# The passage between two transformer layers in other orders: FFN rows, token halves and down weights

## The edit

The last round's list puts TQ1, H0 and H1 ahead of O3, and TQ2 and TP are issued by TensorE behind FP instead of behind X10. Of each half, ScalarE normalises two tiles and VectorE the other two, with a semaphore for each engine. The statistics of the second half move on VectorE from before X00 to behind X10. One part of the decay masks moves behind GT on ScalarE, and the first exponential from before X01 to before KA00. The down weights' transposes move from between AT1_0 and GU2_1 to around LG1, ahead of RT1. The second half's routing moves from DN_0 to DN_1. PSUM banks of layer 1's list are turned by seven.

```diff
--- before.py
+++ after.py
@@ -307,7 +307,8 @@
 
         r_ready, r_act, r_dve = [sem(name) for name in ("r_ready", "r_act", "r_dve")]
 
-        post_step, sums_done, x2_bias, x2_done = [sem(name) for name in ("post_step", "sums_done", "x2_bias", "x2_done")]
+        post_step, sums_done, x2_bias, x2_act, x2_dve = [
+            sem(name) for name in ("post_step", "sums_done", "x2_bias", "x2_act", "x2_dve")]
 
         n_high, n_low, hot_done, gate_zero, rt_step = [sem(name) for name in "n_high n_low hot_done gate_zero rt_step".split()]
 
@@ -354,8 +355,8 @@
         LAST_TILES = ["V0", "Q10", "K10", "V1", "K11", "Q11", "V2", "Wo", "V3", "AV01", "FT", "AV00", "E0", "F0", "F1", "E1",
                       "E2", "E3", "E4", "E5", "AV11"]
         LAST_TILE_BANKS = [0, 1, 0, 1, 0, 1, 0, 1, 0, 1, 1, 0, 4, 1, 5, 4, 6, 7, 4, 1, 0]
-        AFTER_LAST = ["AV10", "O2", "TQ0", "O0", "O1", "O3", "TQ1", "H0", "H1", "GT", "FP", "TQ2", "TP"]
-        BANKS_LAST = [5, 2, 6, 3, 7, 0, 4, 1, 2, 6, 5, 7, 4]
+        AFTER_LAST = ["AV10", "O2", "TQ0", "O0", "O1", "TQ1", "H0", "H1", "O3", "GT", "FP", "TQ2", "TP"]
+        BANKS_LAST = [5, 2, 6, 3, 7, 4, 1, 5, 2, 1, 6, 3, 4]
         NAMES = WITH_TILES + AFTER
         BANKS = TILE_BANKS + [4, 5, 1, 0, 2, 3, 1, 0, 2, 3]
         ROUND = Order(NAMES, ACT_READS, DVE_READS, BANKS)
@@ -403,7 +404,7 @@
             oc, st, ot, po = [f"{n}_{r - 1}" if r else None for n in ("OC", "ST", "OT", "PO")]
             kv, s0, s1, s2, s3 = [f"{n}_{r}" for n in ("KV", "SC0", "SC1", "SC2", "SC3")]
             if i == 1:
-                names = [moe[0], moe[1], kv, at0, at1, "WD0", "WD1", "WD2", moe[2], moe[3], dn]
+                names = [moe[0], moe[1], kv, at0, at1, moe[2], moe[3], dn]
             elif i == 2:
                 names = [moe[0], moe[1], "SC0_0", "SC1_0", "SC2_0", "SC3_0", at0, at1, moe[2], oc, st, kv, moe[3], s0, s1, ot, dn,
                          s2, s3, po]
@@ -414,9 +415,10 @@
                 names = [s0, s1, s2, s3, oc, st, kv, at0, at1, f"OC_{r}", ot, dn, po, f"OT_{r}", f"PO_{r}"]
             return [name for name in names if name]
 
-        PRE1 = ["X00", "X10", "LG0", "QA00", "RT0", "QA10", "X01", "X11", "KA00", "LG1", "KA10", "RT1"] + \
+        PRE1 = ["X00", "X10", "LG0", "QA00", "RT0", "QA10", "X01", "X11", "KA00", "KA10", "WD0", "LG1", "WD1", "WD2", "RT1"] + \
             [f"GU{j}_0" for j in range(4)]
-        L1 = Order(PRE1 + [name for i in range(1, NT + 1) for name in step(i)], ACT1, DVE1, 8)
+        L1_NAMES = PRE1 + [name for i in range(1, NT + 1) for name in step(i)]
+        L1 = Order(L1_NAMES, ACT1, DVE1, [(n + 7) % 8 for n in range(len(L1_NAMES))])
         r1 = Round(L1, banks8, 0, 0, 0)
 
         block = ctx.enter_context(nc.Block())
@@ -941,15 +943,15 @@
             decay_masks(0)
             high(["TQ0"], r)
             decay_masks(1)
+            high(["TQ1", "H0", "H1", "GT"], r)
             decay_masks(2)
-            high(["TQ1", "H0", "H1", "GT"], r)
             decay_masks(3)
 
             def normalised(c):
                 act.wait_ge(x2_bias, c + 1)
-                for t in range(4 * c, 4 * c + 4):
+                for t in range(4 * c, 4 * c + 2):
                     nc.scalar.activation(x2[:, t, :], acc[:, t, :], ACT.Identity, scale=rows[:, 0, t:t + 1],
-                                         bias=rows[:, 2, t:t + 1]).then_inc(x2_done, 1)
+                                         bias=rows[:, 2, t:t + 1]).then_inc(x2_act, 1)
 
             normalised(0)
 
@@ -1007,7 +1009,7 @@
                                      accum_out=y_sums[:, i, 1:2]).then_inc(y_step, 1)
 
             for name in L1.names:
-                if name in ("X01", "GU0_0"):
+                if name in ("KA00", "GU0_0"):
                     c = int(name == "GU0_0")
                     act.wait_ge(sel_done, c + 1)
                     nc.scalar.activation(pb[:, 4 * c:4 * c + 4, :], lg[:, 4 * c:4 * c + 4, :], ACT.Exp).then_inc(pb_done, 1)
@@ -1268,7 +1270,7 @@
             low(["AV10", "O2"], r)
             ffn(u, r, 2)
             ffn(u, r, 3)
-            low(["O0", "O1"], r)
+            low(["O0", "O1", "H0", "H1"], r)
 
             def tile_sums(tiles, after):
 
@@ -1288,14 +1290,20 @@
                 nc.vector.tensor_scalar(rows[:, 0, tiles[0]:tiles[-1] + 1], mv[:, tiles[0]:tiles[-1] + 1, 1], EPS_LN, None,
                                         ALU.add).then_inc(post_step, 1)
 
+            def normalised(c):
+
+                dve.wait_ge(sums_done, c + 1)
+                for t in range(4 * c + 2, 4 * c + 4):
+                    nc.vector.tensor_scalar(x2[:, t, :], acc[:, t, :], mv[:, t, 0:1], rows[:, 0, t:t + 1],
+                                            ALU.subtract, ALU.mult).then_inc(x2_dve, 1)
+
             tile_sums(range(4), "O1")
             half_stats(0)
-            low(["O3", "H0", "H1"], r)
+            low(["O3", "GT"], r)
+            normalised(0)
             tile_sums(range(4, 7), "O3")
-            low(["GT"], r)
             ffn_out(u, r)
             tile_sums(range(7, NT), "FP")
-            half_stats(1)
             link(nc.vector.memset(top[:], 0.0))
 
 
@@ -1419,8 +1427,10 @@
                 if name in L1.read_by_dve:
                     low1(name)
                 if name == "X10":
+                    half_stats(1)
                     for k in range(KT):
                         norm_low(k, 0)
+                    normalised(1)
                 if name == "KA10":
                     for k in range(KT):
                         norm_low(k, 1)
@@ -1430,7 +1440,7 @@
                     routing(0)
                     dve.wait_ge(hot_done, 1)
                     group_weights(0)
-                if name == "DN_0":
+                if name == "DN_1":
                     routing(1)
                 if name[:3] == "GU3" and name != f"GU3_{NT - 1}":
                     group_weights(int(name[4:]) + 1)
@@ -1687,7 +1697,7 @@
                 heads(u, r)
                 after_heads(u, r, AFTER)
             heads(PAIRS - 1, last_round)
-            after_heads(PAIRS - 1, last_round, AFTER_LAST[:-2])
+            after_heads(PAIRS - 1, last_round, AFTER_LAST)
 
 
 
@@ -1720,7 +1730,8 @@
 
             def token_transposes(name):
                 g, k, c = free1(name), int(name[1]), int(name[2])
-                pe.wait_ge(x2_done, 4 * c + 4)
+                pe.wait_ge(x2_act, 2 * c + 2)
+                pe.wait_ge(x2_dve, 2 * c + 2)
                 transposes(g, [x2[:, 4 * c + t, k * P:(k + 1) * P] for t in range(4)], ident[:]).then_inc(r_ready, 1)
 
             def logits(name):
@@ -1834,8 +1845,6 @@
                     down_weights(name)
                 elif name[0] == "X":
                     token_transposes(name)
-                    if name == "X10":
-                        after_heads(PAIRS - 1, last_round, AFTER_LAST[-2:])
                 elif name[:2] == "LG":
                     logits(name)
                 elif name[:2] == "RT":
```

## What the kernel has to compute

```python
# layer 0
xn = layernorm(x)
x = x + causal_attention_16_heads(xn) + bitlinear(gelu(bitlinear(xn, w_fc)), w_proj)
# layer 1
xn = layernorm(x)
x = x + decayed_chunk_attention(rmsnorm(xn), qkv, proj) + moe(xn)

def moe(x):
    probs = softmax(x @ gate_weight.T)            # 32 experts
    top_val, top_idx = top_k(probs, 8); top_val /= top_val.sum()
    w_tg = sum of top_val over the experts of each of 8 groups
    act = silu(gate) * up                         # of each group's dominant expert
    return sum_g w_tg[g] * (act_g @ down_g.T)
```

## Where the time went without the edit

| what | us |
|---|---|
| median of 3 runs | 700.19 (699.14 to 700.38) |
| the profiled execution, its own time | 700.33 |
| its span in the profile | 698.5 |
| TensorE busy | 663.2 (95%) |
| VectorE busy | 519.9 (74%) |
| ScalarE busy | 385.0 (55%) |
| GpSimd busy | 194.1 (28%) |

### One profiled run, no edit

The page is one execution under the profiler, slowest core; times in us unless marked ns, Lnnn a source line. Parts: engine busy times, 40 slices in busy tenths (PEclk is TensorE's granted clock), DMA queues, the critical chain, the costliest instruction groups (busy, mean ns, idle before and its releaser), DMA issues.

```text
span 698.5 us, 13881 instructions
## 1 busy us (share of the span) xinstructions
PE 663.2 (95%) x4290; PEld 597.2 (85%) x4290; DVE 519.9 (74%) x1294; ACT 385.0 (55%) x841; POOL 194.1 (28%) x305
## 2 busy tenths in 40 slices
PE   3699999999999999999999999999999878999997
PEld 2488898989888988989898889889898768999996
DVE  5767878677877778786778777787767859577773
ACT  2646746673765567466737655674567754133222
POOL 2323302320331133023203311330242273142213
PEclk9779999999999999999999999999999989999999
DMA  8400100010001000001100010010043029657340
GB/s 290 176 1 31 35 18 0 30 49 0 15 23 41 0 23 27 28 0 30 49 0 15 23 41 0 16 33 0 1 96 93 2 76 195 93 182 106 55 68 16
DMA packets 40254, 34.50 MB, mean 49 GB/s; under 512 B 4994, under 2 KB 39074, under 8 KB 39970
## 3 DMA queue, kind: packets, MB, share of 16 engines
q1 hardware_dynamic: 40226, 34.15, 19.5%
HBM read 24.18 MB, written 9.96 MB: 49 GB/s over the span
## 4 chain that ended last, share of the span: by engine, by line
PE 84%; DVE 10%; ACT 3%; issue 2%; DMA 1%; POOL 0%; DVEq 0%; ACTq 0%
PE gp L1471 11%; PE gp L1473 10%; PE gp L1472 10%; PE tp L1477 10%; PE sc L1522 5%; PE sc L1521 5%; PE sc L1524 5%; PE sc L1807 4%; PE gp L1477 3%; PE sc L1472 3%; PE sc L1473 3%; PE sc L1471 2%; PE sc L1583 2%; PE tp L1593 2%; PE tp L1471 2%
## 5 line engine op out<-in xcount | busy, mean ns | idle before, releaser
L703 POOL TENSOR_SCALAR prob<-prob,rinv 128x1024 f32<-128x1024 f32 (+7 forms) x128 | 95.6, 748 | 209.1 <-DVE rinv L1159 209.1
L867 ACT ACTIVATE prob<-sc,nmax 128x1024 f32<-128x1024 f32 (+7 forms) x128 | 95.1, 743 | 84.7 <-DVE nmax L1154 84.7
L1477 PE MATMUL tp<-ident,prob 128*128 128x128 f32 x576 | 85.9, 275 | 1.3 <-DVE pT1l L1167 0.6
L1154 DVE CUSTOM_DVE_ANT_1 sc<-sc,mask 128x1024 f32<-128x1024 f32 (+1 forms) x64 | 65.9, 1030 | 19.4 <-PE sc L1524 18.9
L1477 PEld LDWEIGHTS tp<-ident,prob 128*128 128x128 f32 x576 | 67.2, 140 | 15.3 <-DVE pT1l L1167 8.3
L1167 DVE TENSOR_TENSOR pT1l<-tp,pT1h 128x512 fp32r<-128x512 f32 (+3 forms) x128 | 69.3, 583 | 3.3 <-ACT pT1h L876 2.2
L876 ACT ACTIVATE pT1h<-tp 128x512 fp32r<-128x512 f32 (+3 forms) x128 | 59.3, 517 | 15.6 <-PE tp L1477 15.0
L1471 PE MATMUL gp<-pT1h,vh 128*128 128x512 f32 (+2 forms) x128 | 49.0, 383 | 0.0
L1472 PE MATMUL gp<-pT1l,vh 128*128 128x512 f32 (+2 forms) x128 | 46.0, 359 | 0.0
L1473 PE MATMUL gp<-pT1h,vl 128*128 128x512 f32 (+2 forms) x128 | 45.9, 359 | 0.0
L876 ACT ACTIVATE pT0h<-tp 128x512 fp32r<-128x512 f32 (+1 forms) x64 | 27.3, 438 | 27.1 <-PE tp L1477 25.1
(11 more groups left out here) (508 smaller groups left out, 2062.1 us busy)
## 6 DMA issues: line engine op xcount, KB each, us to landing
qk_scratch<-stagh SPq DMA_DIRECT2D x16, 256.0 KB, 3.5
st_q<-qk_scratch SPq DMA_DIRECT2D x16, 192.0 KB, 5.1
st_k<-qk_scratch SPq DMA_DIRECT2D x16, 192.0 KB, 5.6
raw_q<-in_L_attn_W_Q_dram SPq DMA_DIRECT2D x8, 256.0 KB, 2.7
raw_k<-in_L_attn_W_K_dram SPq DMA_DIRECT2D x8, 256.0 KB, 2.8
raw_v<-in_L_attn_W_V_dram SPq DMA_DIRECT2D x8, 256.0 KB, 3.0
raw_q<-in_L_attn_W_O_dram SPq DMA_DIRECT2D x8, 256.0 KB, 2.5
qk_scratch<-stagl SPq DMA_DIRECT2D x8, 256.0 KB, 3.1
```

The source lines that it names most:

```text
L703: nc.gpsimd.tensor_scalar(prob[s % 4][:, 0:w], prob[s % 4][:, 0:w], rinv[:, s % 4:s % 4 + 1], 1.0, ALU.mult, ALU.mult).then_inc(pn_done, 1)
L867: nc.scalar.activation(prob_view(prob[s % 4], TILE[s]), score_view(sc[s % 2], TILE[s]), ACT.Exp, scale=-1.0, bias=nmax[:, s % 4:s % 4 + 1] ...
L1154: nc.vector.tensor_tensor_reduce(score_view(sc[s % 2], i), score_view(sc[s % 2], i), mask_view(i), -1.0, 3e38, ALU.add, ALU.min, nmax[:, s ...
L1477: last = nc.tensor.transpose(g[:, k * P:(k + 1) * P], b, idn)
```

## Timing with the edit

About level: a run takes 0.43% less time than it did.

The changed kernel takes 697.38 us (median of 5 runs, 696.99 to 697.64) against 700.38 us before in the same session: ratio 0.9957, 95% interval 0.9943 to 0.9972, so 3.0 us faster. The profiled execution has a span of 695.6 us.

What follows compares the result with a forecast made beforehand. Bound by dependences between engines where the change acts: about 6 us to the first expert product, plus some masked-score wait, less about 1 us routing and nearly 1 us clock, gives about 5.2 us: 695.0 us, range 692.6 to 698.4 us.

Steps and rivals of the forecast that it cites:

- what is gained before 610 us reaches the end one for one: After 610 us TensorE never rests (10.00 of 10.00 us busy), so any earlier gain shortens the kernel by the same amount.
- the removed 3.3 us wait for the FFN rows moves the token transposes by only about 0.7 us and the first half's logits by about 1.3 us: First half: turning H0 and H1 ahead of O3 hides most of TensorE's wait, but next work still needs normalised tokens.
- the second half's token low parts are done at about 566.4 us: Second half: X01 and X11 turned ahead of the keys, their low parts done at about 566.4 instead of 568.7 us.
- the clock may be pulled down once more, for nearly 1 us: Scattered short TensorE waits around 554 to 561 us may lower the clock; nearly 1 us taken off the gain.
- the routing logits come 4.1 us sooner and the first expert product about 6 us sooner: VectorE: logits at about 570.9 instead of 575.03 us; losing 1.88 us of down-weight low parts makes about 6 us.
- some of the 1.3 us wait for masked scores goes: Further gain from part of the 1.3 us wait for masked scores; the prediction gave this part no size.
- the moved routing takes about 1 us back: Later routing puts about 2 us of VectorE work in front of two masked scores, costing about 1 us.

## Review

### Why the prediction was right in direction and short in its sum

**The main cause.** The kernel is 3.0 us faster because layer 1's list now has the last keys (KA10) and the down weights' transposes between the second half's first keys and the turning back of its routing logits. With this reordering alone, on the kernel before, the kernel took 697.42 us, ratio 0.9953 (0.9940 to 0.9967); the full change takes 697.38 us, ratio 0.9957. With the down weights alone put back it took 699.97 us, ratio 0.9995: nothing gained. What the weights' new place gives is mostly TensorE's clock: with the weights put back and 15 products that nobody reads in the rests that this leaves, the ratio was 0.9964 (0.9952 to 0.9976), so some 2.2 of the lost 2.7 us came back. The other parts of the change together brought nothing that can be measured: the head start that they give was eaten by a collision on VectorE and by TensorE's clock (below).

**How the order pays.** It fills gaps on two engines. Positions are those in each profiled span. VectorE used to rest 3.70 us before the last keys' low part, as TensorE did those keys only after the second half's logits; that rest is gone, and the routing logits come at 573.46 us instead of 575.03 us, with 1.9 us of weights' work already behind them. TensorE, whose rest ahead of these logits was 2.68 us, now rests 0.80 us, and the granted clock is 1.00 from 565 to 680 us, where before it was 0.92 from 565 to 570 us and 0.74 from 570 to 575 us. The clock matters: with the weights alone put back TensorE rested 2.12 us there and the granted clock was 0.50 from 570 to 575 us; with 15 unread products in the gaps it stayed at 1.00, and the time went from 699.97 to 698.17 us though VectorE did the weights' low parts late again.

**The prediction's steps, one by one.**

- That what is gained before 610 us reaches the end one for one: held. TensorE has no rest from 610 to 680 us, before or after. Counted from a common anchor, the end of VectorE's last pass over the hidden rows (548.84 us before, 549.09 us after), the second chunk output starts 3.2 us sooner, and the kernel ends 3.0 us sooner.
- That the removed 3.3 us wait for the FFN rows moves the token transposes by only about 0.7 us and the first half's logits by about 1.3 us: roughly held. From the same anchor X00 starts 0.3 us sooner (556.46 us in the span instead of 556.52 us) and X10's low part ends 1.0 us sooner (559.12 instead of 559.86 us), with the logits right behind it, 1.0 us sooner too. The wait became 0.6, 1.9 and 1.7 us at other places. With the FFN rows put back behind O3 the kernel took 697.09 us, ratio 0.9965 (0.9953 to 0.9976), level with the changed kernel: its tokens came 1.9 us later, and it missed the collision of the next step.
- That the second half's token low parts are done at about 566.4 us: this step failed. They were done at 569.1 us (567.84 + 1.27), later than the 568.7 us of before. The time went to two things that the sum did not have there. First, VectorE's subtraction of the maxima took 1.73 us instead of 0.29 us, as it fell inside GpSimd's 2.01 us affine select of the decay masks; before, the affine select was over at 565.68 us, ahead of the subtraction at 566.24 us. The earlier first half had brought the subtraction forward, and the later statistics had set GpSimd back, from 563.67 to 565.10 us. With the affine select made to wait for the subtraction the kernel took 695.61 us, ratio 0.9932 (0.9920 to 0.9945), 1.8 us less than the changed kernel. By the ratios this is about 1.5 us less than with the list's order alone (0.9953, 0.9940 to 0.9967), so the other parts seem worth about that much once the collision is gone; the two intervals overlap a little. Second, the clock.
- That the clock may be pulled down once more, for nearly 1 us: the term was right by itself. The granted clock was 0.53 from 560 to 565 us, behind two long rests (1.90 and 1.74 us) rather than scattered short ones, and at full clock the chain on VectorE reached the queries 0.92 us sooner. What the term missed is that this 0.92 us also decides whether the subtraction meets the affine select: with TensorE kept busy in its two longest waits the kernel took 695.03 us, ratio 0.9929 (0.9917 to 0.9942), 2.35 us below the changed kernel, which is about 0.92 + 1.44 us. The two losses overlap: taking either away removes the subtraction's delay.
- That the routing logits come 4.1 us sooner and the first expert product about 6 us sooner: measured 1.6 us and 3.4 us in the spans (582.88 us instead of 586.30 us), 1.8 and 3.7 us from the anchor. The 1.9 us between them, the weights' low parts moved forward, was right. The first term is the one mis-sized, by 2.5 us, of which 1.44 us is the subtraction and about 0.9 us the clock, which the forecast took off elsewhere.
- That some of the 1.3 us wait for masked scores goes, and that the moved routing takes about 1 us back: the second held, and the first was counted too large. The sum of 5.2 us comes out of 6 us less 1 and 1 us only if about 1.2 us of this wait go, and 0.5 us went: it fell from 1.28 to 0.78 us. Between the first and the second chunk output 1.0 us was given back, 0.77 us of it a new wait for masked scores, right behind the 2.1 us of routing that was put there.

The forecast was 5.2 us and 3.0 us came. Of the missing 2.2 us the subtraction is 1.44 us, and the wait for masked scores, of which about 1.2 us was counted and 0.5 us went, is about 0.7 us. What the sum had wrong in the main was the belief that the first half's head start would carry into the second half. It was lost at the subtraction: 0.72 us ahead of before at the queries' low part (563.89 against 564.61 us in the spans), 0.45 us behind at the second half's tokens (567.84 against 567.39 us).

The Trainium skill, page "SBUF — State Buffer", section "Who interferes with whom", states that a VectorE instruction with two SBUF inputs contends with a GpSimd instruction that reads SBUF, not with one that only writes it. The traces agree: the subtraction has both inputs in SBUF and took 1.73 us beside the affine select, which reads its masks, but 0.29 us at 566.24 us in the kernel before, where GpSimd was in a 0.95 us memset that had started at 565.63 us.

Left open: the halves normalised by both engines, the later statistics, the exponential's place and the routing's place were not tried one by one. What is shown is that together with the FFN rows they add nothing to the list's order. Nor was the move of the last keys tried without that of the weights, or the kernel before with unread products in its 2.68 us rest, so how the gain divides between the clock and VectorE's filled rest is shown for the weights alone.

### What to carry to other kernels

Where a change removes a wait of the busiest engine, ask which engine's result the next work needs: here 3.3 us of TensorE's wait went and came back as 0.6, 1.9 and 1.7 us. Independent work (weight transposes, keys) paid here where two engines both had a gap, and where it shortened a rest behind which TensorE's clock had fallen. When a chain on VectorE moves, check what GpSimd runs at the new time: one wait that put a 2.01 us GpSimd instruction behind a 0.29 us VectorE one was worth 1.8 us.

### What the runs showed of the hardware

VectorE's subtraction with two SBUF inputs, 128x128 float32, took 1.73, 1.85 and 1.90 us in three kernels in which it started inside GpSimd's affine select, and 0.29 us in the five in which it did not; in those three it ended 0.13 to 0.14 us behind the affine select.

Two rests of TensorE of 1.90 and 1.74 us, with 1.06 us of transposes between them, were followed by 5 us at about half clock (0.53), one of 2.12 us by more than 5 us of it (0.50, then 0.81), and in the kernel before one of 2.68 us by 0.92 and 0.74. In the kernel with the new list alone a rest of 1.96 us ahead of the first half's logits was not followed by a fall (1.00 from 560 to 565 us). Unread products in the rests, 0.17 us apart, kept the clock at 1.00 in both kernels that had them at the place in question.
